# Row statistics inside the attention's steps, staged values copied by ScalarE, and a first expert layer whose weights wait for two gathers

**Trace summary.** One profiled execution on the slowest core, in us unless ns is written; L12 is line 12 of the kernel. 1 busy time (PEld: TensorE's weight loads), 2 busy tenths in 40 slices (PEclk: granted clock), 3 DMA queues, 4 the chain that ended last, 5 costly groups with the idle time before them and its releaser, 6 DMA issues. The chain is left out here.

```text
span 799.6 us, 16235 instructions
## 1 busy us (share of the span) xinstructions
PE 718.5 (90%) x5277; PEld 595.7 (75%) x5277; DVE 372.2 (47%) x1131; ACT 313.8 (39%) x849; POOL 346.2 (43%) x470
## 2 busy tenths in 40 slices
PE   5868998988897999998899976899999999999994
PEld 2436666665665999997666642799999999999994
DVE  3367777777554745543788857112221222122210
ACT  3415666665433333331466520233223322333231
POOL 5223333333025465442468633455445544554332
PEclk9979999999989999999899987999999999999998
DMA  5965666655578799942345447166453433445311
GB/s 143 213 127 115 121 119 122 126 118 102 181 269 261 244 375 363 351 137 77 78 63 76 124 132 245 47 165 198 107 161 61 107 98 59 84 132 131 65 24 14
DMA packets 146935, 114.68 MB, mean 143 GB/s; under 512 B 50561, under 2 KB 138284, under 8 KB 146858
## 3 DMA queue, kind: packets, MB, share of 16 engines
q1 hardware_dynamic: 136586, 100.59, 46.2%
q0 software_dynamic: 10272, 13.13, 7.9%
HBM read 153.02 MB, written 24.40 MB: 222 GB/s over the span
## 5 line engine op out<-in xcount | busy, mean ns | idle before, releaser
L1090 ACT ACTIVATE e_hT<-e_HP,e_col 128x128 f32<-128x128 f32 x312 | 88.7, 369 | 189.6 <-PE e_HP L1054 179.2
L1054 PEld LDWEIGHTS e_HP<-e_rT,w_up 128*128 128x128 f32 x1248 | 146.2, 192 | 6.6 <-issue 4.6
L1054 PE MATMUL e_HP<-e_rT,w_up 128*128 128x128 f32 x1248 | 147.2, 276 | 3.9 <-issue 3.9
L1066 PE MATMUL e_Y<-w_down,e_hT 128*128 128x256 f32 x624 | 142.0, 381 | 0.0
L1066 PEld LDWEIGHTS e_Y<-w_down,e_hT 128*128 128x128 f32 x624 | 116.4, 192 | 14.4
L1147 POOL DMA_INDIRECT out<-e_yo,d_table x39 | 63.0, 1617 | 131.3 <-DVE e_yo L1115 120.2
L1112 DVE TENSOR_TENSOR e_yo<-e_Y,e_b2b 128x256 f32<-128x256 f32 x39 | 16.6, 424 | 219.2 <-PE e_Y L1066 219.2
L428 DVE TENSOR_REDUCE a_nm<-S 128x2 f32<-128x512 f32 x128 | 83.4, 683 | 46.0 <-PE S L510 45.8
L331 ACT ACTIVATE a_pexp<-S 128x1024 f32<-128x1024 f32 x64 | 64.8, 1016 | 36.4 <-PE S L528 36.1
L508 PE MATMUL S<-a_k,a_q 96*128 96x256 bf16 x256 | 52.9, 282 | 11.2 <-DMA a_k<-scr 7.2
L874 PEld LDWEIGHTS e_HP<-e_rT,w_up 128*128 128x128 f32 x512 | 61.2, 196 | 2.2 <-DVE e_rT L928 1.5
(11 more groups left out here) (340 smaller groups left out, 1210.1 us busy)
## 6 DMA issues: line engine op xcount, KB each, us to landing
w_up<-L_ffn_w_in SPq DMA_DIRECT2D x39, 1024.0 KB
w_down<-L_ffn_w_in SPq DMA_DIRECT2D x39, 1024.0 KB
w_down<-L_ffn_W_in SPq DMA_DIRECT2D x16, 1024.0 KB, 8.5
w_up<-L_ffn_W_in SPq DMA_DIRECT2D x16, 1024.0 KB
e_b2b<-L_ffn_b_in SPq DMA_DIRECT2D x55, 128.0 KB
scr<-a_parts SPq DMA_DIRECT2D x51, 128.0 KB
a_q<-scr SPq DMA_DIRECT2D x17, 192.0 KB, 3.8
a_k<-scr SPq DMA_DIRECT2D x17, 192.0 KB, 4.2
```

The costliest lines, as they stand in the source:

```text
L1054: i = e.matmul(HP[r][:, j, :], w1[:, n % WR, k, P * j:P * j + P], rT[:, r, k, :], start=(k == 0), stop=(k == 1))
L1066: i = e.matmul(Y[r][:, 0:D], hT[:, r, j, :], w2[:, n % WR, j, :], start=(j == 0), stop=(j == NJ - 1))
L1090: i = e.activation(hT[:, r, j, :], HP[r][:, j, :], ACT.Gelu, bias=col[:, n % 4, j:j + 1])
```

**Timings so far.**

| what | us |
|---|---|
| median of 3 runs | 796.27 (794.09 to 799.94) |
| the profiled execution's own time | 801.33 |
| its span, first to last instruction | 799.6 |
| mean granted TensorE clock | 0.959 of full |
| attention's steps, about | 50 to 222 |
| routing of the second layer, about | 200 to 251 |
| its 16 experts | 252 to 370 |

**Computes.**

```python
x = x + tanh(g_xattn[0]) * L0_xattn(layernorm(x), ctx, ctx)  # 16 heads, window 128
x = x + tanh(g_ffn[0])   * L0_ffn(layernorm(x), ...)         # 16 experts, one per row, 128 rows each
x = x + tanh(g_xattn[1]) * L1_xattn(layernorm(x), ctx, ...)  # linear attention
x = x + tanh(g_ffn[1])   * L1_ffn(layernorm(x), ...)         # 8 experts, two per row

# L0_ffn, cut down
score = softmax(xf @ Wg + bg); gate = max(score); idx = argmax(score)
pos   = place of the row in its expert's list; keep = pos < 128
y     = relu(rows_of_expert @ W1[e] + b1[e]) @ W2[e] + b2[e]
```

**Patch.** The BN_STATS are taken out of `variances` into `take`, so that they can stand elsewhere. VectorE's early work on groups 0 to 2 moves from the ends of steps 13 to 16 into `rows_ahead`, which runs between the second and the third head's maximum of steps 11 to 17. `root` of group 2 moves behind the steps. `unstage` goes from GpSimd to ScalarE, its constants stay on GpSimd as `constants`. `xn` moves to up-slots 2 and 3, and `xT` to slot 1, where it has four places for eight blocks and so waits for `s_l`. The up-weights of expert 0 are loaded right behind the first three stores, those of expert 1 when the logits are done; the weights of experts 2 and 3 are issued in a new `late`, which runs behind the small loads and a wait for the second gather (`s_rw[1]`).

```diff
-MEASURE_AT, ROOT_AT = {13: 0, 14: 1, 15: 2}, {14: 0, 15: 1, 16: 2}
+ROOT_AT = {13: 0, 14: 1}
...
                 if n.valid():
-                    heads(n, 0, 3)
+                    heads(n, 0, 2)
+                if n.reg is None:
+                    rows_ahead(n.c)
+                if n.valid():
+                    heads(n, 2, 3)
...
-                if n.reg is None and n.c == NU - 1:
-                    rows_ln.shift(e, 0)
-                    route.normalise(e, 0, GT)
-                if n.reg is None and n.c in MEASURE_AT:
-
-                    g = MEASURE_AT[n.c]
-                    e.wait_ge(s_xw, 4 * 4 * (g + 1))
-                    rows_ln.variances(e, g)
                 if n.reg is None and n.c == NU:
                     route.keep_turned_vector(e, 0)
-                    rows_ln.shift(e, 1)
-                    route.normalise(e, GT, 2 * GT)
-                    rows_ln.shift(e, 2)
-                    route.normalise(e, 2 * GT, EARLY)
...
+            def rows_ahead(c):
+
+                if c == NU - 5:
+                    e.wait_ge(s_xw, 16)
+                    rows_ln.take(e, 0, GT)
+                if c == NU - 4:
+                    e.wait_ge(s_xw, 32)
+                    rows_ln.variances(e, 0)
+                    rows_ln.take(e, GT, GT + 2)
+                if c == NU - 3:
+                    rows_ln.take(e, GT + 2, 2 * GT)
+                    rows_ln.variances(e, 1)
+                if c == NU - 2:
+                    rows_ln.shift(e, 0)
+                    route.normalise(e, 0, GT)
+                if c == NU - 1:
+                    rows_ln.shift(e, 1)
+                    route.normalise(e, GT, 2 * GT)
+                if c == NU:
+                    e.wait_ge(s_xw, 48)
+                    rows_ln.take(e, 2 * GT, EARLY)
+                    rows_ln.variances(e, 2)
+                if c == NU + 1:
+                    route.keep_turned_vector(e, 1)
+                    rows_ln.shift(e, 2)
+                    route.normalise(e, 2 * GT, EARLY)
...
-        self.xn = flat[:, 0:2, :].rearrange("p n (t d) -> p (n t) d", d=D)
-        self.xT = flat[:, 2:4, :].rearrange("p n (u a b t) -> p (n u) a b t", a=2, b=2, t=P)
+        self.xn = flat[:, 2:4, :].rearrange("p n (t d) -> p (n t) d", d=D)
+        self.xT = flat[:, 1, :].rearrange("p (u a b t) -> p u a b t", a=2, b=2, t=P)
...
                 small(0)
                 small(1)
+                e.wait_ge(s_rw[1], 16)
+                head.late(e)
...
                 store_rows(e, K["rows"], route.xn, s_sc, range(3), ready)
+                load(0, 0)
                 load(0, 1)
                 load(1, 1)
                 store_rows(e, K["rows"], route.xn, s_sc, (3,), ready)
+                e.wait_ge(route.s_l, NT // 2)
+                load(1, 0)
+                e.wait_ge(s_b1, 2)
+
+            def late(e):
+                load = lambda n, second: load_w0(e, a, Unit(n), second, K["w2" if second else "w1"][:, n],
+                                                 K["s_w2" if second else "s_w1"][n])
                 e.wait_ge(route.s_t, NT // 2)
                 e.wait_ge(s_sc, 16 * (NT // GT))
-                load(0, 0)
-                load(1, 0)
-                e.wait_ge(route.s_l, NT // 2)
                 load(2, 0)
                 e.wait_ge(lin.s_kc, 2)
                 load(2, 1)
                 load(3, 0)
                 load(3, 1)
-                e.wait_ge(s_b1, 2)
...
-                e.wait_ge(lin.s_kr, IN_FIRST)
-                lin.unstage(e)
+                lin.constants(e)
...
                 route.keep_turned_scalar(e, 7)
+                e.wait_ge(lin.s_kr, IN_FIRST)
+                lin.unstage(e)
                 e.wait_ge(s_b1, 1)
```

More of the change, by code:

```diff
@@ L309, in pool @@
             e.wait_ge(s_zr, 5)
+            rows_ln.root(e, 2)
             rows_ln.root(e, 3)
@@ L434, in step @@
                     norm(m - 1, 0)
-                if n.reg is None and n.c == NU + 1:
-                    route.keep_turned_vector(e, 1)
                 if n.valid():
-                    heads(n, 0, 3)
+                    heads(n, 0, 2)
[3 more added lines that the diff above has]
+                    heads(n, 2, 3)
                 if u.prepared():
@@ L473, in step @@
                     route.keep_turned_vector(e, 3)
+            def rows_ahead(c):
[23 more added lines that the diff above has]
+                    route.normalise(e, 2 * GT, EARLY)
             over_units(e, step)
             e.wait_ge(s_xw, 4 * NU)
+            rows_ln.take(e, EARLY, NT)
             rows_ln.variances(e, 3)
@@ L637, in __init__, with take @@
         self.x, self.eps = x_sb, eps
-        self.s_st, self.s_var, self.s_rs, self.s_nm = (sem(name + n) for n in ("_stats", "_var", "_rstd", "_nmr"))
+        self.s_st, self.s_mv, self.s_var, self.s_rs, self.s_nm = (
+            sem(name + n) for n in ("_stats", "_mv", "_var", "_rstd", "_nmr"))
     def cols(self, g):
         return slice(GT * g, GT * g + GT)
+    def take(self, e, first, end):
+        for t in range(first, end):
+            e.bn_stats(self.stats[:, t, :], self.x[:, t, :]).then_inc(self.s_st, 1)
     def variances(self, e, g):
[L645 to L651, removed]
+        e.wait_ge(self.s_st, GT * g + GT)
+        for t in range(GT * g, GT * g + GT):
+            e.bn_aggr(self.mv[:, t, :], self.stats[:, t, :]).then_inc(self.s_mv, 1)
+        e.wait_ge(self.s_mv, GT * g + GT)
         e.tensor_scalar(self.vare[:, self.cols(g)], self.mv[:, self.cols(g), 1], self.eps, None, ALU.add).then_inc(self.s_var, 1)
@@ L730, in keep_turned_vector @@
         e.wait_ge(self.s_t, u + 1)
-        e.tensor_copy(self.xT[:, u], self.T[u % 2]).then_inc(self.s_te, 1)
+        wait(e, self.s_l, u - 3)
+        e.tensor_copy(self.xT[:, u % 4], self.T[u % 2]).then_inc(self.s_te, 1)
     def keep_turned_scalar(self, e, u):
         e.wait_ge(self.s_t, u + 1)
-        e.activation(self.xT[:, u], self.T[u % 2], ACT.Copy).then_inc(self.s_ta, 1)
+        wait(e, self.s_l, u - 3)
+        e.activation(self.xT[:, u % 4], self.T[u % 2], ACT.Copy).then_inc(self.s_ta, 1)
     def multiply(self, e, u):
@@ L743, in multiply @@
             for k in range(2):
-                i = e.matmul(self.logits[:, 2 * u + t, :], self.xT[:, u, t, k, :], self.wg[:, k, :], start=(k == 0), stop=(k == 1))
+                i = e.matmul(self.logits[:, 2 * u + t, :], self.xT[:, u % 4, t, k, :], self.wg[:, k, :], start=(k == 0), stop=(k == 1))
         i.then_inc(self.s_l, 1)
@@ L778, with __init__ @@
 class Head:
-    def __init__(self, sync, tensor, scalar, vector, pool, stored, gates=None):
+    def __init__(self, sync, tensor, scalar, vector, pool, stored, gates=None, late=None):
         self.sync, self.tensor, self.scalar, self.vector, self.pool = sync, tensor, scalar, vector, pool
-        self.stored, self.gates = stored, gates
+        self.stored, self.gates, self.late = stored, gates, late
 def tile_banks(nc, ctx, pre):
@@ L1378, in switch_layer @@
             expert_tiles(nc, sem, "e0_", K, E0, K["rows"], K["y0"], table, ACT.Relu, NJ, load, load_small, lin,
-                         Head(route_sync, route_tensor, route_scalar, route_vector, route_pool, stored), banks)
+                         Head(route_sync, route_tensor, route_scalar, route_vector, route_pool, stored, late=late), banks)
 def load_w0(e, a, n, second, dst, s):
@@ L1514, in unstage, with constants @@
     def unstage(self, e):
+        copy = lambda o, i: e.activation(o, i, ACT.Copy)
+        copy(self.values[:, 0:IN_START, 1:1 + D], self.staging[:, 0:IN_START, 1:1 + D]).then_inc(self.s_kc, 1)
+        copy(self.values[:, NT, 1:1 + D], self.staging[:, IN_START, 1:1 + D]).then_inc(self.s_kc, 1)
+    def constants(self, e):
         e.memset(self.ones[:], 1.0 / D).then_inc(self.s_kg, 1)
         e.memset(self.eps[:], EPS_LN).then_inc(self.s_kg, 1)
-        e.tensor_copy(self.values[:, 0:IN_START, 1:1 + D], self.staging[:, 0:IN_START, 1:1 + D]).then_inc(self.s_kc, 1)
-        e.tensor_copy(self.values[:, NT, 1:1 + D], self.staging[:, IN_START, 1:1 + D]).then_inc(self.s_kc, 1)
     def turn(self, e, t, turned, arrived=None):
```

**After the run.** The kernel now needs 1.1% less time.

The changed kernel takes 785.18 us, the median of 19 runs (782.32 to 794.8), beside 794.76 us for the kernel before (19 runs, 789.73 to 800.34). The ratio is 0.9894, with a 95% interval of 0.9873 to 0.9916: 8.4 us less (6.7 to 10.1). The ratio is of fast executions alone (two of the 19 are slow) and is not the quotient of the two medians, which is 0.988. The forecast was 787.7 against 796.27, a ratio of 0.989.

The account below looks back on a forecast made before the run. TensorE, busy 90% of the span, was taken to bound the kernel. Gains of 4.8 (step 16), 2.1 (gather) and 1.7 us (clock) sum to 8.6, taking the median from 796.27 to 787.7 us, range 784.0 to 793.5.

Parts of the forecast that it names:

- What bounds the kernel: Whole kernel: TensorE, busy 90% of the span, bounds it; time is won only where it stands still or clocks lower.
- The gap in step 16: Attention, step 16: TensorE's wait for `a_on` shrinks by 3.3 us, plus 1.5 us of clock, 4.8 us in all.
- What it costs in steps 11 to 15: Attention: VectorE's moved pieces fit under its wait for TensorE before the third maximum; cost 0, bounds +7.2 and -3.5 us.
- one of its signs: Steps 11 to 15: the third maxima would still stand behind a short wait for TensorE.
- Its upper bound of 7.2 us: Steps 11 to 15: the cost if all five moved pieces count in full, uncovered by VectorE's wait.
- The copy home: Router: moving the copy to ScalarE frees 1.9 us of VectorE, but TensorE's projection hides it; 0, between -1.7 and +0.1 us.
- Rival 2: Router: up to 1.7 us of VectorE's time come through too, 10.3 us in all, 786.0 us; chance 0.12.
- a sign of being wrong: Router: the prediction is wrong if ScalarE's copy ends after the biases are turned.
- Weights behind two gathers: Before the first expert: with late weights held back, the first gather lands sooner, 2.1 us won; the other end is 0.
- 5.3 less 3.2: First gather: 5.3 us from issue's end to first turn before, against 3.2 us to land after the flood; gives 2.1 us.
- The clock behind it: First expert: if the clock holds, the first 32 up-matmuls take 3.73 us, not 5.47; 1.7 us, least sure, 0 to 1.7.
- Expert 2's biases: Expert 2: queued behind late weights, they land 11 to 12 us after the wait; ScalarE wants them at 13.3, so hidden.

Follow-up runs that it names:

- the statistics alone: The kernel before with only the statistics of groups 0 to 2 moved inside the steps, all else as before: 790.52 us, ratio 0.9946.
- the statistics put back: The changed kernel with the statistics back at the ends of steps 13 to 16, all else changed: 790.78 us, ratio 0.9954 to the kernel before.
- more filled: The run with the two gaps filled, plus repeated router products and a moved matmul in further TensorE waits: 786.08 us, ratio 0.9882 to the kernel before.
- the two gaps filled: The changed kernel with 1.5 router products moved into TensorE's last two waits at attention's end: 784.46 us, ratio 0.9885 to the kernel before.

**Why the prediction was right, point by point.**

**What bounds the kernel** held: TensorE's busy share is 91%, and each term came from its gaps or its clock.

**The gap in step 16**, 4.8 us: measured 4.9 in the timelines (8.11 to 3.26 us), of which 3.25 are the wait and 1.6 the clock, forecast 3.3 and 1.5; 4.3 and 4.8 us in the time (the statistics alone against before, the changed kernel against the statistics put back: 0.9954 less 0.9894 of 794). The step itself, `a_on` gone and the exponential next, is what the rows show.

The gain lasts to the end of attention. From the end of unit 15's last maximum to attention's last turn are 23.66 us before, 24.25 with the statistics put back, and 18.80 in ten of the eleven profiles of the changed kernel and its variants with the statistics moved (19.07 in the eleventh; 19.38 with the statistics alone). That turn, forecast near 216.5, came at 211.41, and at 221.22 before. The other 4.9 us lie ahead of the step and are no gain of the change: the last `a_res` started at 180.33 before, 177.17 after and 176.71 with the statistics put back, and from it to the start of unit 15's last two maxima took 15.9, 14.1 and 13.9 us, and 16.4 in the repeat of the changed kernel.

**What it costs in steps 11 to 15**, 0: right, though one of its signs was too hopeful. The third maxima wait for TensorE by 0.51 us in step 12 and 0.17 in step 14, and start without a wait in steps 11, 13 and 15. The steps are no longer for it: from the `a_res` of step 10 to that of step 14 are 39.2 us, and 40.0 before, and TensorE's waits for `a_res` from 120 to 200 us are 1.4 us, and 1.6 before. Its upper bound of 7.2 us was too high for an overrun of full length, which cost about 2.

**The copy home**, 0: right for the reason given. The 1.9 us went into the wait for the counts, 4.67 against 2.78 us at an equally low clock. Rival 2 would need a full clock over the projection, and none of the fourteen profiles had it (3.37 to 3.75 us). ScalarE's copy took 2.64 us, forecast 2.7, and ended just in time. By its row it ends at 221.35 us, 0.16 behind the biases' last turn, which I had named as a sign of being wrong; but the copy of the biases starts 0.05 us behind that turn, and 0.04 us with the copy home on GpSimd, so nothing was lost.

**Weights behind two gathers**, 2.1 us: the mechanism was half right and the size wrong, 3.4 measured. The step that failed is the subtraction "5.3 less 3.2": 5.3 us ran from the end of the gather's issue, and 3.2 from its start, as the changed kernel shows, whose rows are there 1.96 us behind the issue's end at the latest. Counted alike it is 6.61 less 3.2. This part and the next together are 5.0 us in the rows, and 3.7 in time by the statistics put back (1.9 to 5.4). And the wait for the gathers is not the sole cause, as the part's name has it: with the homes alone, and the weights in front again, the gap stayed closed. Nor do "5.3 against 3.2" show that the DMA engines take turns, as I wrote: with the statistics alone the gather landed at 243.7 us, 0.7 behind expert 0's biases, which stood behind all six loads. A gather that had waited for the loads would look the same there; what does show the turns stands in the last section.

**The clock behind it**, 1.7 us: 1.6, and in all twelve profiles without the gap the first 32 up-matmuls took 3.84 us. With the gap they took 5.47 both times.

**Expert 2's biases**, "hidden, by 1 to 2 us": wrong. ScalarE waited 1.65 us. I had them landing 11 to 12 us after the wait; they landed 17.0 us after the first late load was issued, at 256.6, and the four loads at 246.4, 250.5, 253.5 and 256.3. The 11.2 us for 4 MB at 375 GB/s left out the start, where only 154 GB/s moved up to 242 us, and what else moved by 256.3, 1.5 of 5.7 MB, 0.8 of them on the gathers' queue. It was not SyncE: its issue of the biases ended at 249.87. TensorE did not feel it.

Summed, the stretches give 4.9 + 3.4 + 1.6 = 9.9 us, where the ratio gives 8.4 (6.7 to 10.1). The forecast's 8.6 had one term too small by 1.3 us, so that it lies so near the 8.4 is in part luck. Whether the 1.5 us between are given back somewhere or are chance, these runs don't settle, but it is not behind the experts' start: from the first up-matmul to the end are 541.2 to 542.4 us in all twelve profiles without the gap, 547.2 before and 544.9 with the statistics alone. The 1.6 us of the clock stand unchanged up to the 16th expert's turns; the further 3.8 and 1.5 us of these two come later, and what they are I don't know.

**What to carry to other kernels.**

Where two edits meet one gap, undo each by itself: here either closed it, and a name for the cause taken from the diff would have been wrong. Take both durations of a difference from the same event, the start of an issue or its end. When one execution differs from the next by more than the change is worth, cost and check a change in the stretch where it works, and use whole times only from many runs.

**What the hardware showed beyond that.**

The clock's half level behind attention's end lasted 7 us in one execution of the changed kernel and 24 in another. It fell after 22 us in which TensorE had one wait of 0.17 us (more filled), and behind short waits in others. Without the matmuls meant to hold it, it came back on the bf16 counts (227.3 us, the counts start at 226.19), and in the kernel before already during the projection, at about 235.9, ahead of both. In seven profiles of the changed kernel or its variants with neither gap filled it fell within 3 us of attention's last turn in five and 8.7 us behind it in two; in the four with the gaps filled, 6.1 to 8.8 us behind it. Among the 24 runs with the two gaps filled 1 was above 789 us; among the 55 of the changed kernel and of its variants of copy, load order and homes, 11 were. That points to the waits at attention's end, and does not show it.

A gather beside 350 GB/s of weight loads took 6.6 us from issue to use, and 3.22 to 3.27 in the twelve profiles in which the loads were held back or nearly done. The Trainium skill ("DMA: Bandwidth & Descriptors", Queues, rings and completion order) has each DMA engine take turns between queues. By that rule a gather pays for sharing and does not stand behind the megabytes, and the changed kernel's trace agrees: its gather of 240.66 us landed at 247.0, while loads issued before it, at 240.01 and 240.52, landed at 250.5 and 253.5. The four gathers from 240.66 to 246.84 us, amid the late loads, took 6.2 to 6.8 us to land, and the first two, with the engines idle at their issue, 3.1 and 2.8.
